# Spare fp32 products on TensorE in the second stage of a macaron block

**Trace summary.** The page is one execution under the profiler, slowest core; times in us unless marked ns, Lnnn a source line. Parts: engine busy times, 40 slices in busy tenths (PEclk is TensorE's granted clock), DMA queues, the critical chain, the costliest instruction groups (busy, mean ns, idle before and its releaser), DMA issues. The chain is left out here.

```text
span 520.1 us, 6805 instructions; the slowest of 8 cores (515.8 to 520.1 us)
## 1 busy us (share of the span) xinstructions
PE 372.1 (72%) x2023; PEld 161.9 (31%) x2023; DVE 412.6 (79%) x928; ACT 309.8 (60%) x797; POOL 175.8 (34%) x244
## 2 busy tenths in 40 slices
PE   2237878868799979898978788833784346586765
PEld 1122222311145444443322132122354113264334
DVE  4988899979898829964999998866877799745884
ACT  1107999889839650688989989932244423442242
POOL 7812000102014430343012020033445689713553
PEclk9857999969899988999999998995587755687599
DMA  4264600001710144026202700000200000000001
GB/s 113 85 142 120 160 11 1 2 1 60 147 37 3 57 100 90 3 63 133 51 0 85 152 9 1 2 0 16 46 1 2 0 0 0 1 1 0 0 1 40
DMA packets 16141, 22.60 MB, mean 43 GB/s; under 512 B 3271, under 2 KB 13386, under 8 KB 15242
## 3 DMA queue, kind: packets, MB, share of 16 engines
q1 hardware_dynamic: 16106, 22.19, 18.4%
HBM read 16.74 MB, written 5.24 MB: 42 GB/s over the span
## 5 line engine op out<-in xcount | busy, mean ns | idle before, releaser
L603 ACT ACTIVATE exps<-ring,f_negmax 128x512 f32<-128x512 f32 x256 | 172.8, 773 | 16.0 <-DVE f_negmax L792 14.6
L792 DVE TENSOR_REDUCE f_negmax<-ring 128x1 f32<-128x512 f32 x256 | 156.8, 675 | 17.4 <-PE ring L988 17.2
L988 PE MATMUL ring<-qs,ks 125*128 125x512 bf16 x256 | 84.5, 395 | 30.3 <-ACT exps L603 27.1
L603 ACT ACTIVATION_READ_ACCUMULATOR exps<-ring,f_negmax 128x1 f32 x256 | 74.9, 293 | 0.0
L999 PE MATMUL f_av<-exps,f_vs 128*32 128x512 f32 x512 | 68.6, 633 | 5.7 <-POOL f_vs L524 5.7
L524 POOL TENSOR_TENSOR f_vs<-f_v,f_inv 128x64 f32<-128x64 f32 x32 | 9.4, 294 | 143.4 <-DVE f_inv L799 143.4
L878 DVE TENSOR_REDUCE a_mx<-ring 128x1 f32<-128x384 f32 (+3 forms) x88 | 50.1, 630 | 8.7 <-PE ring L1017 8.5
L988 PEld LDWEIGHTS ring<-qs,ks 125*128 125x128 bf16 x256 | 21.8, 97 | 108.5 <-ACT exps L603 94.5
L1015 PE MATMUL ring<-ks,qs 125*128 125x128 bf16 (+3 forms) x128 | 30.0, 317 | 4.0 <-DMA qs<-scratch_q 2.5
L1630 ACT ACTIVATE s_silu<-s_gate 128x352 f32<-128x352 f32 x16 | 7.4, 462 | 30.8 <-PE s_up L1931 30.8
L1017 PE MATMUL ring<-mask_qk,identb 128*128 128x128 bf16 (+2 forms) x88 | 22.5, 256 | 0.0
(11 more groups left out here) (242 smaller groups left out, 759.7 us busy)
## 6 DMA issues: line engine op xcount, KB each, us to landing
ks<-scratch_k SPq DMA_DIRECT2D x36, 96.0 KB
qs<-scratch_q SPq DMA_DIRECT2D x12, 288.0 KB
ks<-scratch_k SPq DMA_DIRECT2D x18, 192.0 KB
qs<-scratch_q SPq DMA_DIRECT2D x6, 576.0 KB
scratch_q<-parts_q SPq DMA_DIRECT2D x6, 384.0 KB, 3.2
scratch_k<-parts_k SPq DMA_DIRECT2D x18, 128.0 KB
x<-in_L_attn_x SPq DMA_DIRECT2D x2, 256.0 KB, 3.8
out<-x SPq DMA_DIRECT2D x2, 256.0 KB, 2.3
```

The costliest lines, as they stand in the source:

```text
L603: act.activation(pt[q % NBUF][:, j, i * SEQ:(i + 1) * SEQ], bank("f_scores", n, r), ACT.Exp, bias=f_negmax[:, r % 16:r % 16 + 1], accum_ou ...
L792: dve.tensor_reduce(f_negmax[:, r % 16:r % 16 + 1], bank("f_scores", n, r), AX.X, ALU.max, negate=True).then_inc(f_max_done, 1)
L988: pe.matmul(dst, ks[b][0:MROW, h, kb * P:(kb + 1) * P], qs[b][0:MROW, h, :], start=True, stop=True).then_inc(f_sc_pe, 1)
```

**Old kernel.**

| | us |
|---|---|
| median of 3 runs | 526.55 (523.17 to 530.53) |
| the profiled execution | 522.02, span of its slowest core 520.1 |

**Reference program.**

```python
x = x + 0.5 * _L0_ffn_ref(_layernorm(x), ...)
x = x + _L0_attn_ref(_layernorm(x), ...)
x = x + 0.5 * _L0_ffn_ref(_layernorm(x), ...)
x = x + 0.5 * _L1_ffn_ref(_layernorm(x), w_gate, w_up, w_down)
x = x + _L1_attn_ref(_layernorm(x), ...)
x = x + 0.5 * _L1_ffn_ref(_layernorm(x), w_gate, w_up, w_down)

def _L1_ffn_ref(x, w_gate, w_up, w_down):       # 128 -> 352 -> 128
    gate = fp4_linear(x, w_gate)                # both operands rounded to FP4 in blocks of 16
    y = fp4_linear(x, w_up)
    return fp4_linear(jax.nn.silu(gate) * y, w_down)

def _L1_attn_ref(q_x, ...):                     # 16 heads of 8
    xn = _ln(q_x, ln1_w, ln1_b)
    q, k, v = (xn @ w + b for each)
    fq, fk = jax.nn.elu(q) + 1.0, jax.nn.elu(k) + 1.0
    kv = jnp.einsum('bhnd,bhne->bnde', fk, v)   # a sum over the heads, in each token
    qkv = jnp.einsum('bhnd,bnde->bhne', fq, kv)
    k_sum = fk.sum(axis=1)
    qk = jnp.einsum('bhnd,bnd->bhn', fq, k_sum)
    attn = (qkv / (qk[..., None] + 1e-06)) @ wo + bo
    x = q_x + attn
    h = jax.nn.gelu(_ln(x, ln2_w, ln2_b) @ fc_w + fc_b, approximate=False)
    return x + (h @ proj_w + proj_b)
```

**Patch.**

`spare` multiplies the identity with the gate weights (352 columns, fp32) into a bank whose contents nobody reads then. One such product stands ahead of the gate product of every tile but those of numbers 0 and 8, into the bank of the output projection. `spare_beside_sums` stands ahead of the turn of att of each batch: it waits in turn for each tile's sums over heads (kv_done) and then for each tile's second sums (out_done), and runs two products after each of these eight waits, into the gate bank.

```diff
@@ -39,6 +39,7 @@
 FFN_SCALE = float(D) ** -0.5
 ATT_SCALE = float(DH) ** -0.5
 CONSTS = 2
+SPARE_TILE, SPARE_SUMS = 1, 2
 MLP = 512
 FF = 352
 CH = -(-FF // P)
@@ -1923,8 +1924,27 @@
                 pe.wait_ge(qx["quantised"], n + 1)
                 turn(qx["q"], qx["T_pe"])
 
+            def spare(bank, times):
+
+                for _ in range(times):
+                    pe.matmul(bank[:, 0:FF], ident[:, :], wT[:, 0:FF], start=True, stop=True)
+
+            def spare_beside_sums(n):
+
+                pe.wait_ge(h_done, NT * NB)
+                for t in range(NT):
+                    pe.wait_ge(kv_done[t], n + 1)
+                    spare(ps_gate, SPARE_SUMS)
+                for t in range(NT):
+                    pe.wait_ge(out_done[t], n + 1)
+                    spare(ps_gate, SPARE_SUMS)
+
             def q_gate_up(n, t):
                 j = NT * n + t
+                if n >= NB:
+                    pe.wait_ge(x1_done, NB)
+                if j % (NT * NB):
+                    spare(ps_out, SPARE_TILE)
                 take("gateup", h_done, j + 1)
                 pe.wait_ge(qx["T_done"], n + 1)
                 for bank, m in ((ps_gate, 0), (ps_up, 1)):
@@ -1970,6 +1990,7 @@
                 pe.matmul(bank[:, 0:3 * D], ones[:, :], bias[:, 0:3 * D], start=False, stop=True).then_inc(qkv_pe, 1)
 
             def l_turn_att(n):
+                spare_beside_sums(n)
                 take("turn", attT_done, n + 1)
                 pe.wait_ge(att_done, n + 1)
                 turn(att, attT_pe)
```

**Predicted.** The prediction took the chain in stage two to pass mostly through DVE, with PE's half-speed products only part of it. Its terms, +8 +7 -2 -4.5 = +8.5 us, gave 535 us, range 527 to 545.

**Outcome.** The edit cost 2.5% of the run time.

The changed kernel takes 537.28 us (536.47 to 537.60, 4 runs) against 524.89 us for the kernel before beside it on the same chip: a ratio of 1.0253, 95% interval 1.0218 to 1.0288. The medians differ by 12.4 us. Medians are of all runs, but ratios are taken from the undisturbed runs alone, because any kernel sometimes runs a few per cent slower on one half of the chip; so a ratio is not exactly the quotient of two medians. The profiled execution took 536.47 us, the span of its slowest core 534.5 us (before: 520.1 us).

A forecast was written before the change was run, and what follows sets the result against it.

The forecast's parts named there:

- Beside the sums: Batch 0's sixteen spares, behind batch 1's qkv products, lie beside nothing and run back to back, near 12 us.
- Batch 0: Sixteen spares ahead of the first turn of att move it from 434.3 to about 445, DVE's x1 later: +8 us.
- Batch 1: Sixteen spares following fc take 9.5 us ahead of the turn that started at 454.1, some 7 us uncovered: +7 us.
- proj at full clock: In the attention layer, behind the spares, warm proj gives back 2 us.
- Tile spares: Beside gate products: an earlier full clock saves about 2 us in the first quantised layer, 2 to 3 in the last.
- The stated way to the other side: Clock stays high from the spares through 434 to 490 us, DVE's slack hides most of batch 1's spares: about 524 us.

**Why the prediction was right about the direction and the main cause, and what it missed.**

**What made the kernel slower.** The main cause is the place of the 32 spare products in TensorE's program: they stand directly ahead of the two turns of att. TensorE ran them back to back for 11.2 and 9.5 us at moments when att was already there, and VectorE, which needs the output projection behind the turn for x1, idled 21.6 us at its two x1 additions where it had idled 5.1. Without these products, and with all waits and the tile spares kept, the kernel took 525.8 us against 523.2 before (ratio 1.0043), where the whole change has a ratio of 1.0253. With 24 such products moved to stretches in which TensorE is idle, it was level with the kernel before (1.0003, interval 0.9969 to 1.0037). So neither the waits nor the products as such cost the time, but where they stand; 0.4% is left to the tile spares and the waits. The Trainium skill, TensorE: Matmul & The Clock Gate, "Step-by-step: what each phase is for", says that matmuls stay in program order, only weight loads being pulled ahead. The trace agrees: att was ready at 435.65 us and its turn waited until 445.64, behind products that nobody needs.

**"Beside the sums" is not beside them (step right).** The prediction said that batch 0's spares come behind the qkv products of batch 1, that their semaphores are long satisfied by then, and that they run in one block of near 12 us. They ran from 434.4 to 445.6 us without a gap, and the sums had ended at 431.4.

**Batch 0: forecast +8 us, measured +7.7 (step right).** The turn started 10.0 us after att was ready, against 0.15 us before (att ready at 434.19 us, its turn at 434.34), which is 9.8 us more:

```profile
433.12 1.07 POOL L1577 TENSOR_TENSOR s_att<-s_att_sums,s_rden 128x512 f32<-128x512 f32 x1
```

At the raised clock the way from the turn to x1 took 3.8 us instead of 6.0. What is left, 7.7 us, is the delay of x1. Kept for this batch alone, the products gave a ratio of 1.0101.

**Batch 1: forecast +7 us, measured +9.0 (term too small).** The prediction priced the sixteen products at 9.5 us and took only some 7 of them as uncovered, without saying what would cover the rest. In the kernel before, TensorE idled 0.76 us ahead of the turn that starts at 454.11, so 8.7 us was to be expected. More would have been hidden only if fc had ended earlier: at the raised clock its products would take 4.0 us, as those of batch 1 do. But TensorE had idled 5.41 us ahead of the turn of z2, the clock was back at its lower level (that turn took 1.09 us, not 0.63), fc, partly at that level, took 6.1 us and ended at 462.75, when att was ready at 463.10. All of the block but 0.35 us was exposed. Kept for this batch alone, the products gave a ratio of 1.0153.

**proj at full clock: forecast -2 us, measured -1.6 (right).** The 32 records of proj took 3.84 us instead of 5.46.

**Tile spares: forecast -4 to -5 us, measured +0.2 us in the first layer (+0.9 at the median core) and -2.1 in the last, 1.4 of which they did not bring; alone, a ratio of 1.0043 (step wrong).** Two separate errors.

In the first quantised layer 2 us were expected. In the profiled core x of batch 0 came 0.2 us later after the first gate product, and so did the reciprocal of batch 0. (x of batch 1 came 0.8 us later, but nothing on the way to the reciprocal waited for that.) At the median of the eight cores both came 0.9 us later. The clock was indeed raised early, but where VectorE set the pace, and it had fallen again when TensorE did. Windows of the profile after (us; length; busy us and instructions of PE, PE weight loads, DVE, ACT and POOL; granted clock; DMA share, GB/s):

```profile
360.00:370.00 10.00, 5.88 (x16) 2.87 (x15) 8.37 (x22) 2.29 (x4) 5.39 (x8) 0.84 0.30 68
370.00:380.00 10.00, 8.80 (x20) 4.84 (x19) 7.79 (x23) 3.42 (x8) 4.33 (x7) 0.51 0.00 0
```

At 2.4 GHz the gates at 364 and 368 us started 1.9 and 2.2 us after TensorE had gone idle, waiting for h; it then fell between 369 and 370 us. And in 370 to 380 us a spare is in the way. Where TensorE is behind, there is no idle time for it to fit into:

```profile
375.83 0.90 PE L1961 MATMUL s_hT<-ident,s_hq 128*128 128x128 f32 x3 [0.65 <-POOL s_hq L1550]
376.52 1.38 PE L1930 MATMUL s_out_bank<-wT,ident 128*128 128x352 f32 x2
377.70 1.38 PE L1951 MATMUL s_gate<-wT,s_x_T 128*128 128x352 f32 x2
```

The gate of tile 4 started 1.87 us after this turn of h, before the change 0.97 us after it; on this core the raised clock behind it made up most of that by x of batch 0. The prediction said that one spare "mostly fits the idle time", which holds for the waits of 1.1 us and more, and did not price those tiles that have none.

In the last quantised layer the clock stayed up all the way from 470 us, and the stretch from x after the attention layer to the end gained 2.1 us, at the low end of the 2 to 3 forecast. But 1.4 us of that is the first tile, which has no spare: it was the block beside batch 1's sums that had warmed TensorE. With the block kept and the tile spares taken out, the layer from h of its first tile on took 1.05 us longer than with both; with the tile spares alone, 0.5 us longer than in the kernel before. With the tile spares alone, proj ran at the lower clock for longer, too, on five of eight cores (6.5 to 6.8 us instead of 5.5), and the whole kernel was slower than the kernel before by 0.1 to 0.8%.

**The sum.** +8 +7 -2 -4.5 gave +8.5 us and 535 us; it should have read +7.7 +9.0 -1.6 -1.4 -0.7 +0.2 = +13.2 us in the profiles (a further 1.3 us lie before the first gate product, where nothing was changed and cores differ by more than that), against 12.4 us between the medians. 537.28 us is inside the range of 527 to 545, with the two misses both on the side of a slower kernel: an error of 2 us on the second block and 2.6 us on the tile spares and what was put down to them. That the time came out only 2.3 us above the forecast 535 is in part luck: the kernel before measured 524.89 us beside the change, not the 526.55 from which the forecast started, so the step was 12.4 us where 8.5 had been forecast. The stated way to the other side, that a lasting high clock would hide much of batch 1's products and end at 524 us, had the clock right from 460 us on (granted 0.92 in 460 to 470 and 1.00 behind it, though 0.57 in 450 to 460) and the hiding wrong: nothing in that stretch could cover them.

**What the raised clock is worth.** Something, but not where VectorE's own sums set the time. With 24 of the products moved into stretches in which TensorE is idle, the qkv products of batch 1 took 0.91 us instead of 1.65. TensorE was done 3 us sooner and then waited 4.6 us for att instead of 1.3. x1 of batch 0 came directly behind VectorE's sums, 7.9 us after the reciprocal, with or without a fast TensorE. The reciprocal itself came 0.75 us sooner after x of batch 0, since a step of GpSimd ahead of it no longer waited for a qkv product (0.97 us before). Behind the sums of batch 1, where VectorE waits for TensorE (5.1 us before the change), the raised clock gave 3.0 us in the changed kernel, in proj and ahead of the first gate. Together with the 0.7 us at the end these make about 4.5 us; that is an estimate, as no kernel had them all, and the tile spares' 0.9 us in the first layer would have to be taken off.

**What to carry to other kernels.**

Filler work on an in-order engine belongs ahead of an instruction for which that engine waits anyway, and must be shorter than that wait; a semaphore on the event that it is meant to run beside only sets the earliest time, and the engine's own program may bring it far too late. Read the idle time in front of the instruction to be displaced: 12.4 us ahead of the turn of z took sixteen products free of charge, while the 1.3 and 0.8 us ahead of the turns of att could not take sixteen products of 9.5 us or more. Then ask where TensorE's clock is on the path: ahead of x1 of batch 0 VectorE was busy nearly all the time, and faster products lengthened TensorE's wait from 1.3 to 4.6 us and brought att only 0.75 us nearer; in proj, for which VectorE waits, they gave 1.6 us.

**What the runs showed of the hardware.**

In the kernel before, TensorE was busy without a gap from 424.95 to 433.0 us with fp32 products of 384 columns and, between them, bias products of 3 rows in bf16, and stayed at 1.2 GHz (1.65 us each) to the end. So it was on seven of its eight cores; on the eighth, and on one core each of two other kernels whose program up to there differs at most by the tile spares, the last of the four products ran at 2.4 GHz. In the kernel with the products ahead of att of batch 1 alone:

```profile
434.78 0.91 PE L1988 MATMUL s_pair<-s_wqkv,s_xnT 128*128 128x384 f32 x2
```

The fp32 spares behind the same stretch brought it to 2.4 GHz within the block: sixteen products took 11.2 us, where 1.17 us each would be 18.7 and the 0.59 us each of the second block 9.5. It matters where the clock stands when the block begins: in the kernel without tile spares, x1 of batch 0 came 12.8 us after the reciprocal on the one core on which the clock was up already, and 14.6 to 16.1 us after it on the other seven. Why the first stretch raises it so seldom was not tried.

The clock also moves between like runs. With the same program up to there, the second gate product of the first quantised layer took 0.86, 1.14 and 1.54 us in three of the kernels that have tile spares (364.09, 362.83 and 364.10 us in their traces), and proj took 6.67 us in the kernel without the products beside the sums, where it took 5.46 in the kernel before, since more of it fell to the lower level. Cores of one execution differ as much: in that kernel proj took from 3.84 to 6.78 us on its eight cores. These swings of a microsecond and more are as large as what the tile spares give. The Trainium skill, TensorE: Matmul & The Clock Gate, "What's actually happening", says that the throttled state is the default and that activity releases it. The trace agrees: after 5.41 us without work the turn of z2 of batch 0 took 1.09 us, and that of batch 1, after 1.41 us without work, 0.63.
